# Flamingo block: attention scores computed a second time with keys on partitions, so that the exponentials land already turned

### What does this kernel compute?

```python
qh = interfere(proj(layernorm(x), Wq, bq)); kh = interfere(proj(ctx, Wk, bk)); vh = interfere(proj(ctx, Wv, bv))
scores  = einsum('bhqdm,bhkdm->bhqkm', qh, kh) / sqrt(16)
weights = softmax(scores, axis=keys)
out     = einsum('bhqkm,bhkdm->bhqdm', weights, vh)
x = x + tanh(g_xattn) * (out @ Wo.T + bo)
n = layernorm(x)                                   # then a router: softmax of 64 logits, top 8
x = x + tanh(g_ffn) * (n * sum(top8) + w_dense @ expert_bias)
```

### What was edited?

The scores are still computed with queries on partitions, but only for the maxima. The negated maxima of a quarter of an entry (4 units) are transposed on TensorE, split into a high and a low part, and moved by four DMAs into four additional partitions of the query tile; the key tile has ones in them. A second score product, now with 100 instead of 96 rows and keys on partitions, therefore gives score minus maximum, already turned. One exponential of 128 x 512 writes the tile that weighs v. v has a 17th column of ones, which gives the row sums. Each quarter's weighed sums (17 rows in a block of 32 for each attention) are copied to SBUF, transposed back (4 transposes), multiplied by reciprocals of the sums, and transposed again (2 transposes) into what the output projection reads. The transposes of the weights, their copy, the normalising on GpSimd and the single-attention exponentials are gone. A quarter's query and key tiles are now released by the second product, 9 steps after the first one.

```diff
-    QR = 3 * PR
+    SR = 3 * PR
+    QR = SR + 4
+    VW = 32
+    MOVES = 4
-    RING = 8
-    T_LAG, PV_LAG = 5, 6
-    ACT_COPIES = (5, 10, 15)
+    RING = 4
+    T_LAG, PV_LAG = 9, 10
...
-    AT["att"] = (HU + PV_LAG, UB + PV_LAG)
-    AT["y"] = AT["att"][1] + 3
+    AT["turn_m"] = tuple(UQ * n + 5 for n in range(NQ))
+    AT["copy_out"] = tuple(UQ * (n + 1) - 1 + PV_LAG for n in range(NQ))
+    AT["turn_out"] = tuple(at + 1 for at in AT["copy_out"])
+    AT["turn_att"] = tuple(at + 2 for at in AT["turn_out"])
+    AT["y"] = AT["turn_att"][-1] + 2
...
-                wait(sp, scored, (b - 1) * UB + (n + 1) * UQ)
+                wait(sp, shifted, (b - 1) * UB + (n + 1) * UQ)
...
+            def place_maxima(b, n):
+
+                sp.wait_ge(m_lo, b * NQ + n + 1)
+                for part in range(2):
+                    for a in range(2):
+                        r = SR + 2 * part + a
+                        sp.dma_start(qp[n][r:r + 1, :, :, :].bitcast(F32).rearrange("a q c t -> a (q c t)"),
+                                     mT[n % 2][part][a * HALF:(a + 1) * HALF, :].bitcast(F32)).then_inc(m_in[n], 16)
...
-                wait(pe, exped, U - 1)
+                wait(pe, maxed, U - 1)
...
-                    last = nc.tensor.transpose(pP[u % 2][:, h, :], prob[u % RING][:, h, :], k.ident[:, :])
-                last.then_inc(transposed, 1)
...
+                nc.tensor.transpose(pR[:, 0, :], nmax[n % 2][:, :], k.ident[:, :]).then_inc(m_turned, 1)
+
+            def shift(U, u, b, s):
...
+                wait(pe, exped, U - 1)
                 for h in range(UH):
+                    q, a = half * (UH // 2) + h // 2, h % 2
+                    last = nc.tensor.matmul(pT[u % 2][:, h, :], kbd[n][:, a, q, c, :], qp[n][:, q, c, :],
+                                            start=True, stop=True)
+                last.then_inc(shifted, 1)
...
-                    last = nc.tensor.matmul(pO[c // CH][pair * PR:(pair + 1) * PR, c % CH, :],
-                                            vm[s][:, c * PAIRS + pair, one, :], probT[u % 2][:, h, :],
-                                            start=(one == 0), stop=(one == 1))
+                    last = nc.tensor.matmul(pO[h * VW:(h + 1) * VW, u % UQ, :], va[s][:, u * UH + h, :],
+                                            probT[u % RING][:, h, :], start=True, stop=True)
...
+            def turn_out(b, n):
+
+                pe.wait_ge(out_copied, b * NQ + n + 1)
...
+                for g in range(UQ):
+                    last = nc.tensor.transpose(pR[:, g, :], outT[n % 2][:, g, :], k.ident[:, :])
+                last.then_inc(out_turned, 1)
+
+            def turn_att(b, n):
+
+                pe.wait_ge(normed, b * NQ + n + 1)
+                for c in range(QC):
+                    last = nc.tensor.transpose(pR[:, c, :],
+                                               attq[n % 2][:, c * HE:(c + 1) * HE, :].rearrange("p e d -> p (e d)"),
+                                               k.ident[:, :])
+                last.then_inc(att_turned, 1)
...
-                for h in range(UH):
-                    last = nc.scalar.activation(prob[u % RING][:, h, :], pS[u % 2][:, h, :], ACT.Exp,
-                                                bias=nmax[:, u % RING, h:h + 1], accum_out=den[:, u % RING, h:h + 1])
-                last.then_inc(exped, 1)
...
+                nc.scalar.activation(probT[u % RING][:, :, :], pT[u % 2][:, :, :], ACT.Exp).then_inc(exped, 1)
...
-            def normalise(U, u, b, s):
-                pool.wait_ge(inverted, U + 1)
-                nc.gpsimd.tensor_tensor(prob[u % RING][:, :, :], prob[u % RING][:, :, :],
-                                        rden[:, u % RING, :].unsqueeze(2).to_broadcast([P, UH, P]), ALU.mult).then_inc(normed, 1)
...
+            def normalise(b, n):
+
+                dve.wait_ge(out_turned, b * NQ + n + 1)
+                by_head = pR[:, :, :].rearrange("p g (h w) -> p (g h) w", w=VW)
+                nc.vector.reciprocal(rden[n % 2][:, :], by_head[:, :, DK]).then_inc(inverted, 1)
+                dve.wait_ge(inverted, b * NQ + n + 1)
+                wait(dve, att_turned, b * NQ + n - 1)
+                nc.vector.tensor_tensor(attq[n % 2][:, :, :], by_head[:, :, 0:DK],
+                                        rden[n % 2][:, :].unsqueeze(2).to_broadcast([P, UQ * UH, DK]), ALU.mult).then_inc(normed, 1)
```

More of the change, by code:

```diff
@@ L601, in attention_output_stage @@
     UQ = UB // NQ
-    QR = 3 * PR
+    SR = 3 * PR
+    QR = SR + 4
+    VW = 32
+    HALF = PAIRS * QC
+    MOVES = 4
     LOADS = 9
-    RING = 8
-    T_LAG, PV_LAG = 5, 6
-    ACT_COPIES = (5, 10, 15)
+    RING = 4
+    T_LAG, PV_LAG = 9, 10
     halves = D // BANK
@@ L610, in attention_output_stage @@
     Y_STEPS = 6
-    HU = UB // 2
     ROUND = 2
     STEPS = ROUND * UB
-    MASKS = 8
+    FILLS = 4
     Y_PERIOD = UB // halves
     CHAIN = 9
-    AT = {"mask_v": tuple(range(-MASKS, 0))}
-    AT["att"] = (HU + PV_LAG, UB + PV_LAG)
-    AT["y"] = AT["att"][1] + 3
+    AT = {"fill_v": tuple(1 + 2 * n for n in range(FILLS))}
+    AT["turn_m"] = tuple(UQ * n + 5 for n in range(NQ))
[3 more added lines that the diff above has]
+    AT["y"] = AT["turn_att"][-1] + 2
     AT["x1"] = (AT["y"] + Y_STEPS, AT["y"] + Y_PERIOD + Y_STEPS)
@@ L655, in attention_output_stage @@
         vn = sb("vn", [P, D])
[L656 to L661, removed]
+        va = [sb(f"va{n}", [P, KC * HE, VW]) for n in range(2)]
+        nmax = [sb(f"nmax{n}", [P, P]) for n in range(2)]
+        mT = [[sb(f"mT{n}_{part}", [2 * PAIRS * QC, P], F32R) for part in ("hi", "lo")] for n in range(2)]
+        probT = [sb(f"probT{n}", [P, UH, P]) for n in range(RING)]
+        outT = [sb(f"outT{n}", [P, UQ, P]) for n in range(2)]
+        rden = [sb(f"rden{n}", [P, UQ * UH]) for n in range(2)]
+        attq = [sb(f"attq{n}", [P, UQ * UH, DK]) for n in range(2)]
         att = [[sb(f"att{n}_{part}", [P, KC, P], F32R) for part in ("hi", "lo")] for n in range(2)]
@@ L682, in attention_output_stage @@
         pS = [ps(f"pS{n}", [P, UH, P]) for n in range(2)]
-        pP = [ps(f"pP{n}", [P, UH, P]) for n in range(2)]
-        pO = [ps(f"pO{n}", [P, CH, P]) for n in range(2)]
+        pT = [ps(f"pT{n}", [P, UH, P]) for n in range(2)]
+        pO = ps("pO", [P, UQ, P])
+        pR = ps("pR", [P, UQ, P])
         pY = ps("pY", [P, BANK])
         pZ = ps("pZ", [P, BANK])
-        zeroed = sem("zeroed")
+        zeroed, ones_set = sem("zeroed"), sem("ones_set")
         qk_in = [sem(f"qk_in{n}") for n in range(NQ)]
+        m_in = [sem(f"m_in{n}") for n in range(NQ)]
         v_in = sem("v_in")
@@ L692, in attention_output_stage @@
         stored = [sem(f"stored{n}") for n in range(2)]
-        v_masked = sem("v_masked")
-        scored, maxed, exped = sem("scored"), sem("maxed"), sem("exped")
+        v_filled = sem("v_filled")
+        scored, maxed = sem("scored"), sem("maxed")
+        m_turned, m_hi, m_lo = sem("m_turned"), sem("m_hi"), sem("m_lo")
+        shifted, exped, summed = sem("shifted"), sem("exped"), sem("summed")
+        out_copied, out_turned = sem("out_copied"), sem("out_turned")
         inverted, normed = sem("inverted"), sem("normed")
-        transposed, summed = sem("transposed"), sem("summed")
-        copied, copied_act = sem("copied"), sem("copied_act")
-        att_hi, att_lo = sem("att_hi"), sem("att_lo")
+        att_turned, att_hi, att_lo = sem("att_turned"), sem("att_hi"), sem("att_lo")
         x_biased, projected, x1_done = sem("x_biased"), sem("projected"), sem("x1_done")
@@ L741, in rounds @@
                 step(n + u // STEPS, u % STEPS)
[L743 to L754, removed]
         block = ctx.enter_context(nc.Block())
@@ L780, in store, with batch @@
                 sp.dma_start(out[b], xn[s][:, :]).then_inc(stored[s], 16)
[L782 to L786, removed]
+            def batch(b, s):
+                attend = not isinstance(b, int) or b < B
                 for n in range(NQ):
@@ L789, in batch @@
                         load_quarter(b, n)
+                    if attend and n == 0:
+                        wait(sp, v_filled, FILLS * b)
+                        sp.dma_start(vn[:, :], v[bass.ds(b * S, S), :]).then_inc(v_in, 16)
+                    before = n < 2
+                    if not (isinstance(b, int) and not 0 <= b - before < B):
+                        place_maxima(b - before, (n - 2) % NQ)
                     if n == 0 and not (isinstance(b, int) and not 0 <= b - 2 < B):
@@ L795, in _ @@
             for b in range(ROUND * PEELED):
-                batch(b, b % 2, True)
+                batch(b, b % 2)
             with sp.Fori(PEELED, B // ROUND) as i:
                 for s in range(2):
-                    batch(i * ROUND + s, s, True)
+                    batch(i * ROUND + s, s)
             for b in range(B, B + 4):
-                batch(b, b % 2, False)
+                batch(b, b % 2)
             for s in range(2):
@@ L810, in score @@
```

(178 more changed lines are left out.)

### What does the profiler show before the change?

How to read it: one execution, slowest core, us unless ns; L and a number is a source line. 1 busy time by engine, 2 the same in 40 slices (tenths; PEclk the granted TensorE clock), 3 DMA queues, 4 the chain that set the end, 5 groups by cost and what they waited for, 6 DMA issues and landing times. The chain is left out here.

```text
span 2609.7 us, 52753 instructions
## 1 busy us (share of the span) xinstructions
PE 2426.1 (93%) x16812; PEld 1961.1 (75%) x16812; DVE 1347.1 (52%) x2933; ACT 1111.8 (43%) x4836; POOL 729.5 (28%) x910
## 2 busy tenths in 40 slices
PE   5999999999997799999499999999999999999997
PEld 4898999989997688888367776666666666666675
DVE  4221121212212534433377877778777777777785
ACT  3110111101111211211287776667676776767772
POOL 0000000000000000000165555555555555555552
PEclk9999999999999899999699999999999999999998
DMA  4222222222223233342564544544445454454431
GB/s 130 97 86 85 104 80 96 88 81 104 83 79 113 97 128 140 120 161 97 152 164 114 121 125 114 120 119 117 114 118 122 114 123 111 121 116 123 116 94 41
DMA packets 188731, 288.79 MB, mean 111 GB/s; under 512 B 28464, under 2 KB 126768, under 8 KB 188528
## 3 DMA queue, kind: packets, MB, share of 16 engines
q1 hardware_dynamic: 188000, 285.34, 37.9%
q10 hardware_dynamic: 528, 1.34, 0.2%
HBM read 185.92 MB, written 100.66 MB: 110 GB/s over the span
## 5 line engine op out<-in xcount | busy, mean ns | idle before, releaser
L924 ACT ACTIVATE at_prob<-at_pS,at_nmax 128x128 f32<-128x128 f32 x2048 | 724.1, 371 | 324.7 <-DVE at_nmax L1034 316.3
L996 POOL TENSOR_TENSOR at_prob<-at_prob,at_rden 128x512 f32<-128x512 f32 x512 | 547.3, 1069 | 561.6 <-DVE at_rden L1039 560.9
L1034 DVE TENSOR_REDUCE at_nmax<-at_pS 128x4 f32<-128x512 f32 x512 | 350.5, 685 | 257.4 <-PE at_pS L814 218.6
L924 ACT ACTIVATION_READ_ACCUMULATOR at_prob<-at_pS,at_nmax 128x1 f32 x2048 | 428.3, 209 | 0.0
L835 PE MATMUL at_pO<-at_probT,at_vm 128*32 128x128 f32 x4096 | 328.8, 280 | 46.8 <-DVE at_probT L1044 46.7
L835 PEld LDWEIGHTS at_pO<-at_probT,at_vm 128*32 128x32 f32 x4096 | 190.3, 109 | 212.3 <-issue 130.6
L248 POOL TENSOR_TENSOR q_rstd<-q_rstd,minus_half 128x1 f32<-128x1 f32 x32 | 17.6, 550 | 1165.1 <-DVE q_rstd L336 1165.1
L281 ACT ACTIVATE kv_st_hi<-kv_pO,kv_bias_t 128x256 fp32r<-128x256 f32 x128 | 60.6, 474 | 631.8 <-PE kv_pO L445 631.8
L822 PE MATMUL at_pP<-ident,at_prob 128*128 128x128 f32 x2048 | 310.8, 274 | 0.0
L814 PE MATMUL at_pS<-at_kbd,at_qp 96*128 96x256 f32 x1024 | 253.5, 330 | 29.1 <-ACT at_prob L924 15.5
L1044 DVE COPY at_probT<-at_pP 128x512 f32<-128x512 f32 x416 | 275.3, 662 | 2.4 <-PE at_pP L822 2.2
(11 more groups left out here) (126 smaller groups left out, 3730.0 us busy)
## 6 DMA issues: line engine op xcount, KB each, us to landing
at_qp<-q_hi SPq DMA_DIRECT2D x256, 128.0 KB, 2.9
at_kbd<-k_hi SPq DMA_DIRECT2D x512, 64.0 KB, 2.9
kv_x<-in_ctx_dram SPq DMA_DIRECT2D x32, 512.0 KB, 4.8
k_hi<-kv_st_hi SPq DMA_DIRECT2D x32, 512.0 KB, 2.8
k_lo<-kv_st_lo SPq DMA_DIRECT2D x32, 512.0 KB, 3.7
v_rows<-kv_st_n SPq DMA_DIRECT2D x32, 512.0 KB, 2.7
q_x<-in_x_dram SPq DMA_DIRECT2D x32, 512.0 KB, 8.2
q_hi<-q_st_hi SPq DMA_DIRECT2D x16, 1024.0 KB, 4.4
```

Of the source, the lines that this page charges most:

```text
L924: last = nc.scalar.activation(prob[u % RING][:, h, :], pS[u % 2][:, h, :], ACT.Exp, bias=nmax[:, u % RING, h:h + 1], accum_out=den[:, u % ...
L996: nc.gpsimd.tensor_tensor(prob[u % RING][:, :, :], prob[u % RING][:, :, :], rden[:, u % RING, :].unsqueeze(2).to_broadcast([P, UH, P]), AL ...
L1034: nc.vector.tensor_reduce(nmax[:, u % RING, :], pS[u % 2][:, :, :], AX.X, ALU.max, negate=True).then_inc(maxed, 1)
```

### How long did it take before?

| What | Value |
|---|---|
| Median of 3 runs (lowest, highest) | 2609.39 us (2607.66, 2609.62) |
| Span of the profiled execution | 2609.7 us |
| TensorE busy, whole span | 2426.1 us (93%) |
| VectorE, ScalarE, GpSimd busy | 1347.1, 1111.8, 729.5 us |
| Steady part of the last stage that is looked at | 1400 to 2400 us |
| Units (reductions of L1034) in that part | 398, so one step takes 1000 / 398 = 2.51 us |

### What happened to the run time?

The edit saved 3.1% of the run time.

The changed kernel takes 2527.64 us (median of 4 runs, 2523.96 to 2530.28) against 2608.65 us before: ratio 0.9691, 95% interval 0.9677 to 0.9705, or 81 us less. The forecast was 2660 us, 50 us more than before.

The account below looks back on a forecast made before the run. The prediction took TensorE as the bound: 0.8 + 2.8 - 1.8 = 1.8 us an entry, 58 us for 32, plus 5 to 10 at the ends, taken as 50 in all for possibly shrinking hidden idle time: 2660 us, range 2595 to 2730.

Parts of the forecast that it names:

- Weighing has the same count and width and stays: Weighing of v on TensorE: taken as unchanged by the change, at 0.57 us a step.
- the sum: TensorE's work and idle time: 0.8 + 2.8 - 1.8 = 1.8 us an entry more, 58 us for 32.
- the strongest way to the other side: Weighing in four separate column blocks overlaps, 0.57 to about 0.40 us a step, about 2575 us; any faster result 0.22.
- The exchange of transposes for score products: TensorE: four transposes go, four 128-column products at 0.10 to 0.12 us come; about 0.05 us a step, 0.8 an entry.
- The new transposes: TensorE: seven more for every quarter, 28 an entry, at 0.09 to 0.11 us each, adding 2.8 us an entry.
- The idle time: TensorE's waits of the weighing for the copy vanish, and most idle time with them, saving 1.8 us an entry.
- The ends: Start and finish of the stage: a pipeline deeper by five steps adds some 5 to 10 us.
- The late loads: Query tiles released later leave three steps for nine loads; if they come late, it gets slower still; no size given.

### Why was the prediction wrong?

**The main cause of the result** is the weighing of v on TensorE. Its four products of 128 x 32 weights with 128 columns used to go to two blocks of 32 output columns, two products each, and now go to four blocks, one each. It takes 0.359 us a step instead of 0.585, over 512 steps 116 us. With the changed kernel put back to two blocks, number and size of the products kept and half of the sums overwritten, the time was 2626.7 us instead of 2527.6: 99 us of difference, more than the whole gain of 81. That nothing is accumulated any more is not the cause: in that run nothing was accumulated either, and the weighing took 0.568 us.

**The step that failed** was "Weighing has the same count and width and stays", so that the sum held no gain for it. Records, shape and format did stay, but not their distance. The prediction named this overlap as the strongest way to the other side, put it at 0.17 us a step (87 us) and gave all ways of getting faster together a chance of 0.22; it was 0.226 us a step. A hint was there to be read in the kernel before: eight records with a mean of 280 ns were over in 0.64 us. They overlapped already, so the place where each one writes belonged in the sum. With the four products in one, two and four blocks the weighing took 0.991, 0.568 and 0.359 us. The Trainium skill, page "TensorEngine Tiling (Array Packing)", section "Key Properties", says that tiles of the array operate independently and can load weights and multiply in parallel; these three figures agree.

**The exchange of transposes for score products** was priced at +0.05 us a step and measured at +0.031. A product of 128 columns costs 0.440 / 4 = 0.11 us, at the middle of the 0.10 to 0.12 that was assumed. But four of those less the 0.36 us that the prediction took for the old transposes are 0.04 to 0.12, 0.08 in the middle and not 0.05. The old transposes took 0.409 us on average and not 0.36, so the term came out close only because two slips met.

**The new transposes** (maxima, weighed sums, attention output; 28 for each batch entry) were priced at 2.8 us an entry, 0.175 us a step, and measured at 0.174: right.

**The idle time** was expected to fall by 0.11 us a step and fell by 0.138. The forecast was that the waits for the copy vanish with the busy copying engines. That holds for the larger part: VectorE's copy of the turned weights stood behind other work in VectorE's queue. Of the 64 waits, 54 are of at most 0.8 us and make 24.9 of the 40.9 us from 1400 to 2400 us. In one of them the copy of weights turned at 1889.35 had to let the router's pass over 1024 columns (L1119) and a reduction go first:

```profile
1889.35 0.60 PE L822 MATMUL at_pP<-ident,at_prob 128*128 128x128 f32 x4
...
1889.93 1.71 DVE L1119 SCALAR_TENSOR_TENSOR at_xn<-at_xn,at_w_sum,at_xr 128x1024 f32<-128x1024 f32 x1
1891.57 0.68 DVE L1034 TENSOR_REDUCE at_nmax<-at_pS 128x4 f32<-128x512 f32 x1
1892.17 0.16 DVE L1039 RECIPROCAL at_rden<-at_den 128x4 f32<-128x4 f32 x1
1892.25 0.65 DVE L1044 COPY at_probT<-at_pP 128x512 f32<-128x512 f32 x1
...
1892.96 0.64 PE L835 MATMUL at_pO<-at_probT,at_vm 128*32 128x128 f32 x8 [0.64 <-DVE at_probT L1044]
```

The ten longest waits have another source, which the prediction did not name. They make the other 16.1 us, and each follows a stretch of 2.9 to 4.0 us in which VectorE does nothing at all:

```profile
1918.04 0.69 DVE L1034 TENSOR_REDUCE at_nmax<-at_pS 128x4 f32<-128x512 f32 x1 [3.58 <-issue]
...
1918.74 0.66 DVE L1044 COPY at_probT<-at_pP 128x512 f32<-128x512 f32 x1
...
1919.45 0.64 PE L835 MATMUL at_pO<-at_probT,at_vm 128*32 128x128 f32 x8 [1.75 <-DVE at_probT L1044]
```

They come about 81 us apart, once for every turn of the loop (line 734, two batch entries a turn). The DMA queue that loads instructions moved this much from 1600 to 2300 us:

```profile
q14 instruction: 83, 0.68, 0.5%
```

In the kernel after it moved nothing in this stretch, and VectorE and ScalarE do not stand still at the turn of the loop. That the loading of instructions holds VectorE up is a reading of these rows; no run tests it. TensorE's granted clock also fell to 0.50 for a short time after five of the ten waits, which is why its mean is 0.99 before and 1.00 after.

After, the weighing depends only on one exponential on ScalarE, which is 43% busy, and no wait of the weighing is left. The idle time matters twice: it is a gain of its own, and it is what lets the shorter weighing through. With four blocks put into the old chain of transposes and copies, half of its sums missing, the kernel took 2554.1 us, 55 us less than before, and the idle time rose to 0.239 us a step; in the new chain the same step from two to four blocks brought 99 us.

**The ends** were priced at 5 to 10 us and cost about 37. After the last scores the deeper pipeline costs 10, as said. Of the other 27, 20 are lost in the first 64 steps, and where the last 7 went is open. At the beginning TensorE stayed at 1.2 GHz until 1365 us instead of 1315. From 1315.94 to 1361.39 us (score starts) 19 steps without projection took 2.39 us each, where the same parts add up to 0.319 + 0.440 + 0.359 + 0.174 = 1.29 us at the full clock, an estimate of 21 us lost. Why the clock came back later stays open. It is no fixed price of the new chain: with the four products in two blocks (A, A, B, B) it was back at 1351 us, with all four in one block at 1328.

**The late loads** of query and key tiles were a true but small point: 4.9 us of waits from 1400 to 2400 us.

**What the rest of the change does.** With two blocks kept, the new chain took 2626.7 us against 2609.0. This is slower, as forecast, but by 18 us and not by 50, and not for the reason given. The sum had a steady step 0.11 us longer and ends of 5 to 10 us; measured was a steady step 0.031 us shorter (2.493 instead of 2.524, 16 us in all) and ends of 34 us. That the direction came out was luck. In the steady step the new transposes (+0.174), the exchange (+0.031) and the idle time (-0.147, all of it) were near their prices. The sum had no term for what else got shorter: the projection by 0.045 us, scores and router by 0.026, the weighing by 0.017. A part of this goes with the clock: in the kernel before with only the order of the weighing changed, where the granted clock was 1.00 instead of 0.99, the projection took 0.838 us instead of 0.851. The runs do not say where the rest comes from.

### What carries over to other kernels?

When small products write to a few partitions of PSUM, price the set by the fullest block of 32 partitions, not by the count of products. For four fp32 products of 128 x 32 weights with 128 columns it was 0.36 us with one in each block, plus 0.21 us for every further product in the fullest block. Two layouts with the same number and size of products differed by 99 us in 2600, and reordering them changed nothing while the blocks stayed equally full (ratio 0.9994). And before shortening work on the bounding engine, look at its waits: with the old chain, half of the 108 us saved came back, nearly all as waits for VectorE and ScalarE. And look at how long the other engine was idle before it: a wait for VectorE can mean that VectorE had too much in its queue, or that it stood still at the turn of a loop.

### What was not expected of the hardware?

The order of products over blocks did not matter: A, A, B, B and A, B, A, B took 0.568 and 0.561 us.

Four blocks against one gave 0.991 / 0.359 = 2.8 with 128 columns of fp32. The Trainium skill, page "TensorE: Matmul & The Clock Gate", section "Measured speedup vs the span model", has a speedup of 2.38 for three column tiles with 512 columns.

All products here use the same 128 rows and differ in their column block alone, and still the eight weight loads of a step lie within 0.16 us with four blocks and 0.37 us with two, while a product takes 0.29 us: they overlap with products in flight. The section "The mechanism" of the same page of the Trainium skill says that a weight load overlaps with products in flight only when the row group differs. The measurement decides. The weight loads in the timeline of the kernel after:

```profile
1901.83 0.16 PEld L858 LDWEIGHTS at_pO<-at_probT,at_va 128*32 128x32 f32 x8 [0.36 <-ACT at_probT L974]
```

TensorE ran at half clock for 40 us while it was busy without a gap (the windows from 1325 to 1365 us of the kernel after), and so the price of a new beginning of a stage is not only its extra steps.
